# Up projections in pairs on the two row halves of the array

## The chip, the cores and the metric

The kernel runs on one core of one Trainium2 chip. The metric is the device time of one execution in microseconds (us). Before the change it is 1231.79 us, the median of three runs (1231.46 to 1232.13). TensorE multiplies matrices, VectorE and ScalarE do the elementwise work, GpSimd (POOL) helps, SyncE (SP) issues the transfers.

## The reference

The model takes two images of 32 channels and 128 x 128 points and two texts of 32 tokens, and makes 2 x 288 tokens of width 192 from them. It has five parts: a tokenizer with two layers on the images, one linear attention, one mixture of 8 experts, a stack of 8 transformer layers, and a second mixture of 8 experts. The change is in the stack. One of its layers, for each batch item:

```python
out = out + _msa(_layernorm(out, ln1_g[l], ln1_b[l]), qw[l], qb[l], kw[l], kb[l], vw[l], vb[l])
h = _layernorm(out, ln2_g[l], ln2_b[l])
h = jax.nn.gelu(h @ w1[l].T + b1[l], approximate=False)
out = out + (h @ w2[l].T + b2[l])
```

The attention has 12 heads of width 16 over 288 tokens. `h @ w1[l].T` goes from 192 to 768 columns: this is the up projection. `h @ w2[l].T` goes back: the down projection. All of it is fp32.

## The kernel before, in words

**Tiling.** A batch item has 288 tokens in three tiles of 96. The width 192 lies on partitions as a chunk of 128 rows and a chunk of 64 rows. The hidden width 768 is six blocks of 128. For the up projection, `two_chunks` (line 684, matmul on line 687) runs two matmuls per block m into one PSUM bank: 128 rows of `w1` against 128 rows of `xT`, then the second chunk, whose rows 64 to 127 are zeros in both operands, so that it too is a matmul of 128 rows. The zeros are written once by GpSimd at the start. Two banks (`SIDE` + m % 2, banks 6 and 7) take turns, so block m waits for the GELU of block m - 2.

**Order.** The order of the work on every engine is written out by hand in `half` (line 1172) and is the same for all engines; each engine has a class that does its share of each step (`Tensor`, `Scalar`, `Pool`, `Vector`, `Sync`). One call of `half` does the attention of one batch item and, in the gaps, the MLP and the next layer's query, key and value projections of the other item. A layer is two halves. There are 16 halves: 15 of them hold an MLP of the other item and 15 a projection; the first projection (`project`) and the last MLP (`mlp`) stand alone.

The first phase of a half has 18 row steps u. TensorE computes the scores of two heads for one tile of queries (`row`, line 1372, two matmuls), and VectorE takes their negated maxima (line 1605). Two pairs of banks take turns, so row u waits for the maxima of row u - 2. Between the row steps stand, for the other item: at u = 0 and 1 the end of its attention and the statistics of its second normalization, at u = 3 ten warming matmuls on constants (`warm`, line 1427) and the normalization itself (`apply`, line 1566), at u = 4 the turn of the normalized tiles (`turn`, line 1336, into banks 6 and 7, from where ScalarE scales and shifts them into `xT`, line 1467), from u = 6 to 11 one up projection block each, followed by ScalarE's GELU (line 1501), and from u = 13 on six steps of down projection (line 1446). At u = 12 the maxima are turned (`shift`, line 1383, bank 5).

The second phase has nine steps k: the scores once more in turned form (line 1399), the exponentials on ScalarE (line 1494), the weighing of the values (`weigh`, line 1413: four matmuls on four column parts of 32), and in between the next projection of the other item: its `apply`, its `turn` (line 1336 too, two chunks of 96 rows), VectorE's scaling into `pT` (line 1574), a split into high and low parts, and the query, key and value matmuls.

**Turns.** `turn` uses TensorE's transposes. An older helper for the mixtures, `turn_twice` (matmul on line 845), does its turn with plain matmuls against the identity and writes the second chunk twice, to partitions 0 to 63 and 64 to 127.

**Transfers.** SP loads `w1` in two transfers (128 rows and 64 rows), `w2`, the projection weights and the small vectors once per layer, at the end of a layer's second half (`load_mlp`, `load_project`). The second mixture uses the same `w1` and loads rows 64 to 127 with a third transfer of the same 64 rows.

The functions that the diff touches:

## Time and profile before

| | us |
|---|---|
| median of three runs | 1231.79 |
| the profiled execution | 1231.48 |
| its span, first to last instruction | 1229.8 |
| TensorE matmuls busy | 1051.8 (86%) |
| TensorE weight loads busy | 820.3 (67%) |
| VectorE busy | 748.7 (61%) |
| ScalarE busy | 531.7 (43%) |
| GpSimd busy | 102.4 (8%) |

The mean granted TensorE clock is 0.92 of full speed. Busy shares are means over stages with different limits; what a stage is worth is read from its own stretch. An fp32 matmul leaves two records in the trace, an fp32r matmul or a transpose one. A record of a matmul runs from its dispatch to its modelled end, so records that follow each other overlap. The layers run from about 327 to 1024 us of the span.

### The profile page before, as it was taken

What the parts mean: (1) busy time and instruction counts of PE and PEld (TensorE: products, weight loads), DVE (VectorE), ACT (ScalarE), POOL (GpSimd) and SP (SyncE); (2) the same over time, 40 slices, a digit from 0 to 9 for tenths busy, and PEclk for the clock granted to TensorE, in tenths of its full rate; (3) what the DMA queues carried; (4) which work ended last, traced back from release to release, by engine and by line L of the source; (5) the groups of instructions that cost most, each with busy time, mean ns of one, the idle gap of its engine ahead of it and who ended that gap; (6) DMA issues with size and microseconds to landing.
All of it is one profiled execution on the core that took longest, in us unless ns stands there. A gap on an engine that the chain in (4) does not pass through costs nothing.

```text
span 1229.8 us, 20963 instructions
## 1 busy us (share of the span) xinstructions
PE 1051.8 (86%) x7384; PEld 820.3 (67%) x7384; DVE 748.7 (61%) x1758; ACT 531.7 (43%) x934; POOL 102.4 (8%) x144
## 2 busy tenths in 40 slices
PE   5887836999589899999999999999999975399998
PEld 2665516989547566667766676667667745299998
DVE  0765358666666657666666666666666624655664
ACT  0452102544224554455455545553554442065663
POOL 2001045000000101010100010010101000000000
PEclk9898756999859999999999999999999986599999
DMA  9200001222012121131031021301310302022230
GB/s 339 61 1 1 1 0 36 71 70 70 8 36 55 44 51 45 43 94 41 3 94 44 26 68 43 94 12 32 94 44 0 85 1 71 1 65 70 64 90 14
DMA packets 36126, 64.06 MB, mean 52 GB/s; under 512 B 7000, under 2 KB 22080, under 8 KB 35328
## 3 DMA queue, kind: packets, MB, share of 16 engines
q1 hardware_dynamic: 36096, 63.68, 18.5%
q8 instruction: 17, 0.28, 0.1%
q14 instruction: 13, 0.11, 0.0%
HBM read 41.77 MB, written 0.44 MB: 34 GB/s over the span
## 4 chain that ended last, share of the span: by engine, by line
PE 73%; DVE 14%; ACT 6%; issue 5%; DMA 1%; POOL 1%; ACTq 0%; SPq 0%; POOLq 0%; DVEq 0%
PE bank L687 11%; PE bank L856 10%; PE bank L1446 8%; PE bank L1399 7%; PE bank L1413 6%; PE bank L1762 6%; PE bank L1372 5%; PE bank L911 3%; ACT probs L1494 3%; PE bank L1349 2%; PE bank L1336 2%; DVE minus_max L1605 2%; DVE xn L185 2%; PE bank L1420 2%; PE bank L329 1%
## 5 line engine op out<-in xcount | busy, mean ns | idle before, releaser
L1605 DVE TENSOR_REDUCE minus_max<-bank 96x2 fp32r<-96x576 f32 x288 | 211.8, 749 | 71.6 <-PE bank L1372 69.3
L1494 ACT ACTIVATE probs<-bank 96x576 f32<-96x576 f32 x288 | 170.4, 642 | 59.1 <-PE bank L1399 55.0
L1372 PE MATMUL bank<-qk_stack 127*96 127x288 f32 x576 | 163.8, 371 | 9.3 <-DVE minus_max L1605 7.0
L1399 PE MATMUL bank<-qk_stack 128*96 128x288 f32 x576 | 121.5, 323 | 24.1 <-ACT probs L1494 23.1
L1399 PEld LDWEIGHTS bank<-qk_stack 128*96 128x96 f32 x576 | 74.8, 164 | 84.8 <-ACT probs L1494 77.2
L687 PE MATMUL bank<-xT,w 128*128 128x288 f32 x384 | 113.3, 420 | 6.7 <-ACT xT L1467 6.7
L1372 PEld LDWEIGHTS bank<-qk_stack 127*96 127x96 f32 x576 | 86.5, 169 | 47.6 <-DVE minus_max L1605 27.4
L1446 PE MATMUL bank<-w,hidT 128*96 128x192 f32 x576 | 110.1, 328 | 0.7 <-ACT hidT L1501 0.7
L1413 PE MATMUL bank<-probs,v_ext 128*32 128x288 f32 x1152 | 100.7, 422 | 2.2 <-ACT probs L1494 0.4
L1446 PEld LDWEIGHTS bank<-w,hidT 128*96 128x96 f32 x576 | 89.1, 162 | 3.9 <-issue 2.8
L687 PEld LDWEIGHTS bank<-xT,w 128*128 128x128 f32 x384 | 69.4, 196 | 22.8 <-issue 6.9
L1501 ACT ACTIVATE hidT<-bank,m_cols 128x288 f32<-128x288 f32 x96 | 48.1, 501 | 83.4 <-PE bank L687 83.4
L1762 PE MATMUL bank<-down_parts,hid_parts 128*96 128x192 f32 x576 | 80.4, 255 | 3.0 <-DVE hid_low L1849 2.8
L1762 PEld LDWEIGHTS bank<-down_parts,hid_parts 128*96 128x96 f32 x576 | 72.8, 162 | 5.8 <-DVE hid_low L1849 5.7
L1762 PE MATMUL bank<-down_parts,hid_low 128*96 128x192 f32 x288 | 72.8, 253 | 0.0
L1467 ACT ACTIVATE xT<-bank,m_cols 128x288 f32<-128x288 f32 (+1 forms) x32 | 17.1, 583 | 98.3 <-PE bank L1336 98.3
L1519 POOL TENSOR_TENSOR veps<-mv,eps 128x3 f32<-128x3 f32 x32 | 6.2, 195 | 605.4 <-DVE mv L1560 605.4
L856 PE MATMUL bank<-xA_parts,up_parts 128*128 128x288 f32 x288 | 55.7, 303 | 0.0
L856 PE MATMUL bank<-xA_parts,gate_up_parts 128*128 128x288 f32 x288 | 55.6, 302 | 0.0
L911 PE MATMUL bank<-down_parts,hid_parts 128*96 128x192 f32 x432 | 44.3, 257 | 9.1 <-DVE hid_parts L989 8.5
L1487 ACT ACTIVATE shift_rows<-bank 6x288 fp32r<-6x288 f32 x32 | 12.6, 392 | 89.0 <-PE bank L1383 89.0
L911 PEld LDWEIGHTS bank<-down_parts,hid_parts 128*96 128x96 f32 x432 | 40.8, 162 | 12.0 <-DVE hid_parts L989 10.2
(267 smaller groups left out, 1830.0 us busy)
## 6 DMA issues: line engine op xcount, KB each, us to landing
qk_stack<-qk_parts SPq DMA_DIRECT2D x96, 216.0 KB, 3.6
w<-in_w SPq DMA_DIRECT2D x16, 576.0 KB, 4.5
w<-in_w_a SPq DMA_DIRECT2D x16, 384.0 KB, 4.1
w<-in_w_b SPq DMA_DIRECT2D x24, 192.0 KB, 3.9
patches<-in_patches SPq DMA_DIRECT2D x4, 1024.0 KB, 10.1
gate_up_w<-in_gate_up_a SPq DMA_DIRECT2D x8, 384.0 KB, 3.3
gate_up_w<-in_gate_up_b SPq DMA_DIRECT2D x16, 192.0 KB, 4.2
down_w<-in_down SPq DMA_DIRECT2D x8, 288.0 KB, 4.0
```

The costliest lines, as they stand in the source:

```text
L185: nc.vector.tensor_scalar(dst(i), src(i), mv[0:r, i, 0:1], rstd[0:r, i:i + 1], ALU.subtract, ALU.mult).then_inc(normed, 1)
L687: last = nc.tensor.matmul(out_ap, lhs(c), rhs(c), start=(c == 0), stop=(c == 1))
L856: last = nc.tensor.matmul(out_ap, w, x, start=(k == 0), stop=(k == len(passes) - 1))
L911: last = nc.tensor.matmul(bank[0:TILE, 6 + i % 2, 0:D], hid_parts[:, x * F1C + c, b, tokens], down_parts[:, w, c, :], start=(c == 0 and x ...
L1372: last = nc.tensor.matmul(bank[0:TILE, 2 * (u % 2) + r, 0:TOK], qk_stack[0:SHIFT_ROW, b, 2 * g + r, 0, j * TILE:(j + 1) * TILE], qk_stack[ ...
L1399: last = nc.tensor.matmul(bank[0:TILE, 2 * (u % 2) + r, 0:TOK], qk_stack[:, b, 2 * g + r, 1, t * TILE:(t + 1) * TILE], qk_stack[:, b, 2 * ...
L1413: last = nc.tensor.matmul(bank[32 * r:32 * r + 32, 4 + quad % 2, 0:TOK], v_ext[:, b * NT + t, 4 * quad + r, :], probs[:, (2 * k + r // 2) ...
L1446: last = nc.tensor.matmul(bank[0:TILE, SIDE + j % 2, 0:D], hidT[:, c, j * TILE:(j + 1) * TILE], w2[:, c, :], start=(c == 0), stop=(c == ML ...
L1494: nc.scalar.activation(probs[0:TILE, u % 4, :, :], bank[0:TILE, 2 * (u % 2):2 * (u % 2) + 2, 0:TOK], ACT.Exp, scale=float(DH) ** -0.5).the ...
L1501: nc.scalar.activation(hidT[:, m, :], bank[:, SIDE + m % 2, 0:TOK], ACT.Gelu, bias=m_cols[:, M_B1 + m:M_B1 + m + 1]).then_inc(gelu_ready[b ...
L1605: nc.vector.tensor_reduce(minus_max[:, j, 2 * g:2 * g + 2], bank[0:TILE, 2 * (u % 2):2 * (u % 2) + 2, 0:TOK], AX.X, ALU.max, negate=True). ...
L1762: last = nc.tensor.matmul(bank[0:TILE, TILE_BANKS[i], 0:D], x[:, c, b, tokens], down2_parts[:, w, c, :], start=(c == 0 and x is hid_parts ...
```

## The change: what it does

Blocks are done in pairs, at u = 6, 8 and 10, each pair in two banks of its own (6 and 7, 4 and 5, 6 and 7). A pair is four matmuls: the first chunk of both blocks on 128 rows, then the second chunk of the one block on rows 0 to 63 and of the other on rows 64 to 127. So the last 64 rows of `w1` and of `xT` lie on both partition halves: SP loads those weights twice, the turn writes its second chunk twice (with plain matmuls against the identity in place of transposes, in the query projection's turn too), and the scale and shift columns of that chunk are laid out twice. GpSimd no longer clears `w1`. A pair waits for the GELU that read its banks; `shift`, which writes bank 5, waits for the GELU of block 3. The third transfer of the second mixture moves into `load_w1`.

```diff
--- before.py
+++ after.py
@@ -1113,6 +1113,7 @@
         QUERY_AT = 3
         DOWNS = 2 * NT
         SIDE = 6
+        UP_BANK = (6, 7, 4, 5, 6, 7)
         WARM = 10
 
         class Steps:
@@ -1252,7 +1253,8 @@
 
         def load_w1(sp, n):
             sp.dma_start(w1[:, 0, :], one("w1_a", n)).then_inc(w1_in, 16)
-            sp.dma_start(w1[0:64, 1, :], one("w1_b", n)).then_inc(w1_in, 16)
+            for r in (0, 64):
+                sp.dma_start(w1[r:r + 64, 1, :], one("w1_b", n)).then_inc(w1_in, 16)
 
         def load_w2(sp, n):
             sp.dma_start(w2[:, :, :].rearrange("p c n -> p (c n)"), one("w2", n)).then_inc(w2_in, 16)
@@ -1318,11 +1320,9 @@
             load_w1(sp, n + 1)
             sp.wait_ge(down_done1[1], n * NT + NT)
             load_w2(sp, n + 1)
-            sp.dma_start(w1[64:128, 1, :], a["w1_b"][n + 1]).then_inc(w1_in, 16)
             with sp.Fori(0, E2 - 1) as e:
                 sp.wait_ge(w_lo, e * 2 + 2 * E1 + 1)
                 load_w1(sp, e + LAYERS + 1)
-                sp.dma_start(w1[64:128, 1, :], one("w1_b", e + LAYERS + 1)).then_inc(w1_in, 16)
                 sp.wait_ge(w_lo, e * 2 + 2 * E1 + 2)
                 load_w2(sp, e + LAYERS + 1)
 
@@ -1333,9 +1333,10 @@
                     for j in range(NT):
                         pe.wait_ge(l_normed[b], (2 * n + second) * NT + j + 1)
                         for c in range(2):
-                            last = nc.tensor.transpose(bank[0:chunks[c], SIDE + c, j * TILE:(j + 1) * TILE],
-                                                       xn[:, b * NT + j, c * chunks[0]:c * chunks[0] + chunks[c]],
-                                                       ident[0:TILE, 0:TILE])
+                            for r in (0, 64) if second and c else (0,):
+                                last = nc.tensor.matmul(bank[r:r + chunks[c], SIDE + c, j * TILE:(j + 1) * TILE],
+                                                        xn[:, b * NT + j, c * chunks[0]:c * chunks[0] + chunks[c]],
+                                                        ident[0:TILE, 0:TILE], start=True, stop=True)
                             if j == NT - 1:
                                 last.then_inc(l_turned[b], 1)
 
@@ -1377,6 +1378,8 @@
 
                 def shift(self, b, n, c):
                     pe.wait_ge(row_taken[b], n * ROWS + (c + 1) * ROWS // 2)
+                    if c == 0 and (b == 1 or not isinstance(n, int)):
+                        pe.wait_ge(gelu_ready[1 - b], (n if b else n - 1) * MLPC + 4)
                     if c == 1:
                         pe.wait_ge(shift_copied[b], 2 * n + 1)
                     for j in range(NT):
@@ -1428,12 +1431,19 @@
 
                 def up(self, b, n, m):
                     if m == 0:
-                        pe.wait_ge(w1_in, n * 32 + 32)
+                        pe.wait_ge(w1_in, n * 48 + 48)
                         pe.wait_ge(xT_up[b], 2 * n + 2)
-                    if m >= 2:
-                        pe.wait_ge(gelu_ready[b], n * MLPC + m - 1)
-                    two_chunks(bank[:, SIDE + m % 2, 0:TOK], lambda c: w1[:, c, m * 128:(m + 1) * 128],
-                               lambda c: xT[:, c, b, :]).then_inc(up_done1[b], 1)
+                    if m % 2:
+                        return
+                    if m >= 4:
+                        pe.wait_ge(gelu_ready[b], n * MLPC + m - 2)
+                    for k in range(2):
+                        nc.tensor.matmul(bank[:, UP_BANK[m + k], 0:TOK], w1[:, 0, (m + k) * 128:(m + k + 1) * 128], xT[:, 0, b, :],
+                                         start=True, stop=False)
+                    for k in range(2):
+                        half_rows = slice(64 * k, 64 * k + 64)
+                        nc.tensor.matmul(bank[:, UP_BANK[m + k], 0:TOK], w1[half_rows, 1, (m + k) * 128:(m + k + 1) * 128],
+                                         xT[half_rows, 1, b, :], start=False, stop=True).then_inc(up_done1[b], 1)
 
                 def down(self, b, n, k):
                     j, second = divmod(k, 2)
@@ -1462,10 +1472,9 @@
                         nc.scalar.activation(table_carrier[:, :], eps5[0:1, 0:1], ACT.Gelu)
                         act.wait_ge(l_mvec_in, n * 32 + 32)
                         for c in range(2):
-                            r = CH[c]
                             act.wait_ge(l_turned[b], 4 * n + 2 + c + 1)
-                            nc.scalar.activation(xT[0:r, c, b, :], bank[0:r, SIDE + c, 0:TOK], ACT.Identity,
-                                                 scale=m_cols[0:r, c:c + 1], bias=m_cols[0:r, 2 + c:3 + c]).then_inc(xT_up[b], 1)
+                            nc.scalar.activation(xT[:, c, b, :], bank[:, SIDE + c, 0:TOK], ACT.Identity,
+                                                 scale=m_cols[:, c:c + 1], bias=m_cols[:, 2 + c:3 + c]).then_inc(xT_up[b], 1)
 
                 def weight_parts(self, n):
                     act.wait_ge(l_qkv_in, n * 16 + 16)
@@ -1498,7 +1507,7 @@
                     if m == 0:
                         act.wait_ge(l_mvec_in, n * 32 + 32)
                     act.wait_ge(up_done1[b], n * MLPC + m + 1)
-                    nc.scalar.activation(hidT[:, m, :], bank[:, SIDE + m % 2, 0:TOK], ACT.Gelu,
+                    nc.scalar.activation(hidT[:, m, :], bank[:, UP_BANK[m], 0:TOK], ACT.Gelu,
                                          bias=m_cols[:, M_B1 + m:M_B1 + m + 1]).then_inc(gelu_ready[b], 1)
                     if m == MLPC - 1:
                         nc.scalar.activation(table_carrier[:, :], eps5[0:1, 0:1], ACT.Exp)
@@ -1770,7 +1779,7 @@
                     act.wait_ge(w2_in, (e + LAYERS) * 16 + 16)
                     nc.scalar.activation(down2_parts[:, 0, :, :], w2[:, :, :], ACT.Copy).then_inc(w_hi, 1)
                 else:
-                    act.wait_ge(w1_in, e * 48 + LAYERS * 32 + 48)
+                    act.wait_ge(w1_in, e * 48 + LAYERS * 48 + 48)
                     nc.scalar.activation(up2_parts[:, 0, :, :], w1[:, :, :], ACT.Copy).then_inc(w_hi, 1)
 
             def high(e, k):
@@ -1930,7 +1939,7 @@
         def _(pool):
 
 
-            for w in (a_w, router_w, w1, gate2_w):
+            for w in (a_w, router_w, gate2_w):
                 nc.gpsimd.memset(w[64:128, 1, :], 0.0)
             nc.gpsimd.memset(xT[64:128, 1, :, :], 0.0).then_inc(pool_const, 1)
             pool.wait_ge(pool_const, 1)
@@ -2037,9 +2046,11 @@
     p["qkv"] = blocks.reshape(LAYERS, HALF, -1)
     half = lambda v: [col(v[k:k + HALF]) for k in range(0, v.size, HALF)]
     apart = lambda l: [col(f(f"L1_attn_{n}b")[l, GROUPS * c:GROUPS * (c + 1)].T.reshape(-1)) for c in range(2) for n in "qk"]
+    twice = lambda v: [col(v[:128]), col(np.tile(v[128:], 2))]
     per_layer = lambda of: np.stack([np.concatenate(of(l), 1) for l in range(LAYERS)])
     p["p_cols"] = per_layer(lambda l: half(f("L1_attn_ln1_g")[l]) + half(f("L1_attn_ln1_b")[l]) + apart(l))
-    p["m_cols"] = per_layer(lambda l: [c for n in ("ln2_g", "ln2_b", "b1") for c in cut(f("L1_attn_" + n)[l])])
+    p["m_cols"] = per_layer(lambda l: [c for n in ("ln2_g", "ln2_b") for c in twice(f("L1_attn_" + n)[l])]
+                            + cut(f("L1_attn_b1")[l]))
     p["p_row"] = f("L1_attn_vb").reshape(LAYERS, 1, D)
     p["m_row"] = f("L1_attn_b2").reshape(LAYERS, 1, D)
     first = np.concatenate([f("L1_attn_w1").transpose(0, 2, 1), f("L1_ffn_w1")])
```

## Rows read from the trace of the kernel before

**Rows 1.** The page's costliest groups: count, busy us, mean ns, idle before, releaser
```profile
L1605 DVE TENSOR_REDUCE minus_max<-bank 96x2 fp32r<-96x576 f32 x288 | 211.8, 749 | 71.6 <-PE bank L1372 69.3
...
L687 PE MATMUL bank<-xT,w 128*128 128x288 f32 x384 | 113.3, 420 | 6.7 <-ACT xT L1467 6.7
```

**Rows 2.** Chain of waits, first phase of one half: start us, us, what
```profile
467.44 0.90 PE bank L1336 x5
...
468.85 0.59 ACT xT L1467
...
469.48 1.24 PE bank L687 x4
470.71 0.27 PE bank L1372 x2
470.98 0.97 PE bank L687 x4
```

**Rows 3.** Windows, from first up to first down: busy (count), clock, DMA share
```profile
469.48:477.49 8.01, 8.01 (x42) 6.38 (x42) 4.70 (x7) 3.04 (x7) 0.00 (x0) 1.00 0.00 0
```

**Rows 4.** Timeline, VectorE in that stretch: start, us, line, [idle before <-releaser]
```profile
472.25 0.75 DVE L1605 TENSOR_REDUCE minus_max<-bank 96x2 fp32r<-96x576 f32 x1 [0.48 <-PE bank L1372]
```

**Rows 5.** Chain of waits, second phase of that half
```profile
495.98 0.62 PE bank L1413 x8
496.60 0.70 PE bank L1399 x4
```

**Rows 6.** First attention's projection: its timeline row, its window with the clock
```profile
153.60 10.67 PE L687 MATMUL bank<-a_proj_w,a_attT 128*96 128x192 f32 x24
...
153.60:164.00 10.40, 10.40 (x25) 4.71 (x24) 1.75 (x5) 2.35 (x3) 0.00 (x0) 0.50 0.00 0
```

**Rows 7.** Groups by shape, the two kinds of turn
```profile
L1336 PE MATMUL bank<-ident,xn 96*128 96x96 f32 x48 | 14.3, 307 | 11.0 <-DVE xn L1566 11.0
L1336 PE MATMUL bank<-ident,xn 96*64 96x96 f32 x48 | 12.1, 254 | 0.0
...
L845 PE MATMUL bank<-ident,xn 96*64 96x96 f32 x48 | 4.9, 377 | 0.0
```

**Rows 8.** Turn of the first mixture: weight loads in the timeline, and its window
```profile
194.40 0.94 PEld L845 LDWEIGHTS bank<-ident,xn 96*64 96x64 f32 x12 [0.17 <-issue]
...
195.56 1.36 PEld L845 LDWEIGHTS bank<-ident,xn 96*128 96x128 f32 x6 [0.22 <-issue]
...
193.70:198.40 4.70, 4.59 (x32) 3.73 (x32) 3.75 (x7) 1.31 (x3) 4.70 (x5) 0.50 0.00 0
```

**Rows 9.** Timeline, normalization ahead of the turn
```profile
467.01 0.95 DVE L1566 TENSOR_SCALAR xn<-R,mv,rstd 96x192 f32<-96x192 f32 x3
```

**Rows 10.** Chain of waits, turn of the query projection
```profile
489.00 0.56 PE bank L1336 x5
...
490.08 0.58 DVE pT L1574
```

**Rows 11.** Transfers at a layer's end: issue, us to landing, window with DMA share
```profile
458.95 0.55 SPq L1255 DMA_DIRECT2D w<-in_w_b  x1
...
w<-in_w_b SPq DMA_DIRECT2D x24, 192.0 KB, 3.9
...
463.00:465.00 2.00, 1.65 (x13) 1.39 (x13) 1.90 (x6) 0.00 (x0) 0.00 (x0) 1.00 0.98 287
```

**Rows 12.** Timeline of the start, GpSimd
```profile
1.36 0.73 POOL L1934 MEMSET w<- 64x768 f32 x1
```

**Rows 13.** Timeline, the first query turn and the last up projections
```profile
330.85 1.17 PE L1336 MATMUL bank<-ident,xn 96*96 96x96 f32 x6 [9.43 <-DVE xn L1566]
...
1007.98 8.43 PE L687 MATMUL bank<-xT,w 128*128 128x288 f32 x24 [1.15 <-ACT xT L1467]
```

**Rows 14.** Another half: window from its first up, its first down projection
```profile
927.45:937.90 10.45, 10.45 (x46) 8.22 (x47) 5.35 (x8) 3.85 (x7) 0.00 (x0) 0.84 0.00 0
...
937.19 1.02 PE L1446 MATMUL bank<-w,hidT 128*96 128x192 f32 x5
```

## The prediction

> **What bounds the kernel now.** I read the page's costliest groups first, then the chain of waits through one layer, then the stretches that the chain names. The groups [rows 1] show two candidates in the attention layers: VectorE's row maxima (749 ns each, 288 of them) and TensorE's up projections (line 687, 384 records). Each fp32 matmul leaves two records, so these are 192 matmuls: 8 layers, 2 batch items, 6 hidden blocks, 2 chunks. The chain [rows 2] settles which is on the path. In one half it runs through VectorE's normalization, TensorE's turn (line 1336), ScalarE's xT, and then, without a break, through TensorE: 0.97 us of up projection, 0.27 us of row scores, six times, then the down projections. The window of that stretch [rows 3] has TensorE busy 8.01 of 8.01 us at full clock, VectorE 4.70. So there TensorE sets the time, and VectorE waits 0.48 us before each maximum [rows 4]. A microsecond saved or lost between the turn and the down projections passes to the end: the 15 halves that hold an up projection follow each other in series.
>
> **The up projections.** Four records take 0.97 us, so one matmul takes 0.485. Per half, twelve full-height matmuls become six full and six of 64 rows. If the 64-row ones run two at a time, the stretch holds 6 + 3 of 0.485 instead of 12: -1.455 us. The trace of before has no pair on the two row halves; it has pairs and quadruples on column parts. Line 1413 does four matmuls on four column parts in 0.62 us [rows 5], where one alone needs 0.485 and four in a row 1.94, in fp32 as here. So I take the pair as concurrent, with 0 as the other end.
>
> **What the switching costs.** The same rows price it. The four cost 0.62 - 0.485 = 0.135 us beyond one matmul, and the four records behind them (line 1399) take 0.70 where the same length needs 2 x 0.27 = 0.54 [rows 2]: 0.16 more. Going into the divided array and back therefore costs about 0.30 us. A change in row height shows too: the projection of the first attention alternates chunks of 128 and 64 rows, and its 24 records take 10.67 us at half clock [rows 6], 0.44 each; 192 columns need at half clock some 0.33 by the up projection's own rate (0.97/4 x 192/288 x 2). That is 0.11 per record, 0.23 per change of height, 0.46 per round trip at half clock. At full clock the bounds are 0.23 (all of it scales) and 0.46 (none does). Going back and forth with weights of 128 columns instead of 32 I estimate at 0.38, and three round trips per half at +1.14 (0.7 to 1.4). Net for the up projections: -0.31 us per half.
>
> The Trainium skill ("TensorE: Matmul & The Clock Gate", Part 3: Packing small matmuls — row/col tiling) says a packed group spans one matmul's duration plus some 4 ns for each further tile. Line 1413's 0.62 us against 0.485 does not agree with that once the way in and out is counted. By that rule alone, with nothing else growing, the estimate would be 1231.5 - 16 x 1.455 = 1208; it appears below as part of a rival.
>
> **Row 13.** Now an up projection stands behind every row score from 6 to 11, and VectorE's maximum of row u runs beside it. In the change, pairs stand behind rows 6, 8 and 10, and nothing behind 11 but row 12 and the shift. Row 13 uses row 11's banks again and waits for its maximum: 0.04 us to start, 0.75 of work, 0.04 to signal, and 0.27 for weights and first results, as the first up projection shows that follows a wait (1.24 against 0.97 [rows 2]): 1.10. TensorE has only row 12 and the shift to put beside that, 0.27 + 0.16. The wait is new: +0.65 us (0 if the maximum starts earlier than I count). Queued behind row 13 are all down projections, and the whole second phase behind these. The waits that the diff adds itself (shift on the fourth GELU, up on the GELU two blocks back) are for work finished more than 1 us before; nothing.
>
> **The turn before the up projection.** Six transposes become nine plain matmuls. The record counts [rows 7] give the price of this: line 1336 has one record per transpose (48 of each form for 16 x 3), line 845, which already does the doubled turn with plain matmuls, two per matmul (48 records for 24). Its timeline [rows 8], at half clock, gives 1.16 us for the twelve records of the 64-column parts and 1.53 for six of 128 columns, each with one switch. With 0.16 per pass of 96 columns, side by side two and two, the first leaves 0.20 for a switch, the second 0.22 per record. At full clock: chunk 0 takes 2 x 0.11, chunk 1 2 x 0.08. In line 845 all tiles of a chunk go together; in the change each tile does chunk 0, then chunk 1, so the array is divided and joined again for each of the three tiles: 0.22 + 0.16 + 0.30 = 0.68 us per tile. The last tile's chunk 0 is ready at 2 x 0.68 + 0.22 + 0.08 = 1.66 us after the first starts. Now the three normalizations take 0.95 us [rows 9], so the third ends some 0.63 after the first, and its transposes need 0.14: 0.77. The xT activations start 0.9 us later, and up with them: +0.9 per half. TensorE's other work there (rows 5 and 6) does not cover it; it waits with them. Lower bound +0.4, if dividing costs nothing.
>
> **The turn before the query projection.** It becomes plain matmuls as well: twelve records instead of six. Five records precede the first chunk's signal now, ten after; at 0.08 each +0.41 us. The chain [rows 10] passes through just this turn, VectorE's pT and the split on ScalarE, which stands ahead of the next exponential, and TensorE waits for that. So it is on the path in 15 halves; 0 is the other end.
>
> **What costs nothing.** The last 64 rows of the weights are loaded twice, 192 KB more per layer. At the end of a layer the DMA engines are full [rows 11], so all behind it on SP's queue (vectors, w2, next qkv) lands some 0.7 us later. The weights land 3.9 us after an issue at about 459, up starts at 469.5: over 5 us of cover. Without it the price would be those 0.7 per layer. The removed memset (0.73 us, POOL, at 1.4 us [rows 12]) lies beside the first patch loads. xT on 128 partitions instead of 64 is as long.
>
> **The sum.** Per half: -0.31 + 0.65 + 0.9 + 0.41 = +1.65; 15 halves +24.8. Outside them: the first query turn at half speed (1.17 us for its six [rows 13]), +0.8; the last MLP, which stands alone and partly at half clock (8.43 us [rows 13]), +1.9 for its turn and -0.8 for its pairs. Together +26.7 on the profiled execution's 1231.5 (span 1229.8 and 1.7 around it; the median of three is 1231.8): **1258 us**, slower.
>
> **Rivals.**
> - *The halves don't run side by side* (the change doesn't do what it says). For it: no row-half pair in this trace. Against: column parts in fp32 do [rows 5, 8]. Price: the 1.455 is not saved, 16 times, +23: 1281. 9%.
> - *The clock.* In one half of the 15 the stretch behind the turn is granted 0.84 [rows 14], and up takes 9.74 us instead of 8.01: +1.7. Before it TensorE waits for xT, and that wait grows by 0.9. If eight more halves fall so, +14: 1272. Against: the turn's own matmuls fill part of the longer wait. 14%.
> - *No change.* The array is divided and joined at no cost (weights loaded during the drain). Then up -1.455 + 0.65, turn +0.4, query turn +0.41: 0.0 per half, 1232. For it: the 0.30 is read next to ScalarE's exponentials. Against: it stands without these too [rows 6, 8]. 6%.
> - *Faster.* The round trip costs under 0.14 us, place: the pairs, and the maximum of row 11 is done in time. Then the pairs' -1.455 outweighs 0.4 + 0.41 from that point on; at zero -0.65 per half, 1222, and 1208 if the turns hide too. For it: TensorE idles before up and in the second phase, so longer turns could partly fit. Against: they end in the signal that others wait for. 9%.
> - *The forecast*, 62%, with its own range of 1246 to 1268 from the bounds of switch and wait.
>
> Range for 8 in 10: 1240 to 1276; below lie the no-change and faster cases, above nearly the whole first rival. A measurement of this kernel tells 0.2% from no change. Faster 0.09, same 0.06, slower 0.85.
>
> **What would show it.** Line 1336 with 480 records instead of 192; in its timeline 0.6 to 0.7 us per tile; xT 0.9 us later after xn. The up window from 8.0 to some 8.3 us with TensorE no longer busy throughout: a gap ahead of row 13 that ends on minus_max. The two 64-row matmuls of a pair starting within 0.02 us of each other (wrong if 0.24 or more apart), with a gap of about 0.1 us ahead of them and behind them. A layer of 86.5 us instead of 83.3. The forecast is wrong if the layer is shorter than 84 us, or if the turn's matmuls follow each other without gaps.

## The result, and the profile after

The changed kernel takes 1275.08 us (median of four, 1273.64 to 1275.64) against 1231.62 for the kernel before: a ratio of 1.0352, with an interval of 1.0334 to 1.037. It is slower, and by more than was forecast: 1258 was expected, and the measured time lies just below the upper end of the stated range (1276). The profiled execution took 1273.64 us with a span of 1271.9, that is 42.2 us more than the 1231.48 of the profiled execution before.

The page's lines that answer to [rows 1], first the clock by slices; a group's columns are count, busy us, mean ns, idle before, releaser:

```profile
PEclk9898757999679999999999999999999987589999
...
L1614 DVE TENSOR_REDUCE minus_max<-bank 96x2 fp32r<-96x576 f32 x288 | 208.0, 748 | 105.4 <-PE bank L1373 104.6
...
L1337 PE MATMUL bank<-ident,xn 96*64 96x96 f32 (+2 forms) x480 | 57.6, 281 | 20.8 <-DVE xn L1575 20.8
...
L1441 PE MATMUL bank<-xT,w 128*128 128x288 f32 x192 | 70.8, 501 | 1.2 <-ACT xT L1476 1.1
```

Line 1337, the turn, has 480 records where line 1336 had 192. The full-height up matmuls (line 1441) are 192 records, half of the 384 of before. Their mean of 501 ns is higher than the 420 of [rows 1], though one takes 0.24 us in a stretch at full clock (below): part of them run at a lower clock. VectorE waits 105.4 us ahead of its maxima instead of 71.6. The clock by slices shows none of this: in the stretch of the layers a 9 stands for 90% or more, and 40 slices are too coarse.

**One half at full clock.** The chain of waits through the stretch that [rows 2] showed, here in a half of the other batch item (start us, us, what):

```profile
429.78 1.89 PE bank L1337 x14
431.75 1.08 ACT xT L1476 x2
432.97 1.21 PE bank L1441 x4
434.18 0.69 PE bank L1445 x4
434.86 0.70 PE bank L1373 x4
435.57 0.97 PE bank L1441 x4
...
439.59 0.45 PE bank L1373 x2
440.06 0.77 DVE minus_max L1614
440.86 0.51 PE bank L1373 x2
```

The halves of the two batch items differ a little in the kernel before, so this half is compared with one of the same item. First the kernel before, then the changed one: xn to first up, then first up to first down; and the latter in a later half of the changed kernel (busy time and count of each engine, clock, DMA share):

```profile
425.17:427.79 2.62, 1.74 (x10) 0.99 (x11) 2.55 (x7) 1.07 (x2) 1.41 (x1) 1.00 0.00 0
427.79:435.87 8.08, 8.07 (x41) 6.38 (x42) 4.64 (x7) 3.12 (x7) 0.00 (x0) 1.00 0.00 0
```

```profile
429.35:432.97 3.62, 2.89 (x22) 2.03 (x23) 2.14 (x6) 1.07 (x2) 1.40 (x1) 1.00 0.02 5
...
432.97:441.21 8.24, 7.79 (x42) 4.95 (x43) 4.89 (x8) 3.36 (x7) 0.00 (x0) 1.00 0.00 0
...
476.41:485.61 9.20, 8.76 (x43) 5.37 (x43) 5.17 (x8) 3.37 (x7) 0.00 (x0) 0.88 0.00 0
```

At full clock the up stretch takes 8.24 us instead of 8.08, and the stretch from the start of xn to the first up 3.62 instead of 2.62. For the item of [rows 2, 3, 9] the first half of the loop gives 8.27 instead of 8.01, and 3.47 instead of 2.47. In the chain, VectorE's maximum now stands ahead of row 13 (440.06). The last window is the up stretch one half later: 9.20 us, 0.93 longer than the 8.27 of the same item at full clock, at a granted clock of 0.88.

**The halves, one by one.** The ten warming matmuls (line 1427 before, 1430 after) are issued once in each of the 15 halves. From the first record to the last are 14 halves and one group of these matmuls, some 2 us that are alike in the kernels compared here; this stretch is called the loop below. The line's own view, before and then after:

```profile
L1427 PE MATMUL bank<-ones,ident x300: 272/275/277, 380.6 to 967.3; 128*128 128x128 f32 x150
```

```profile
L1430 PE MATMUL bank<-ones,ident x300: 272/275/277, 383.1 to 1004.3; 128*128 128x128 f32 x150
```

586.7 us became 621.2: +34.5 of the 42.2. Of the rest 2.5 lie ahead of the first record and 5.1 behind the last. Windows over one half each, of the changed kernel, show what happened in between (columns as above):

```profile
383.40:426.60 43.20, 39.97 (x295) 28.07 (x295) 27.11 (x66) 20.81 (x39) 3.50 (x5) 1.00 0.12 32
426.60:470.00 43.40, 39.93 (x296) 28.06 (x295) 26.69 (x65) 20.62 (x38) 3.51 (x5) 1.00 0.24 61
470.00:514.40 44.40, 41.30 (x297) 29.07 (x296) 27.19 (x66) 20.80 (x39) 3.49 (x5) 0.96 0.17 42
514.40:558.80 44.40, 41.32 (x296) 29.00 (x295) 26.71 (x65) 20.50 (x38) 3.50 (x5) 0.96 0.24 60
```

The same 295 to 297 matmul records take 43.2 and 43.4 us in the first two halves, at full clock, and 44.4 in the next two at 0.96. All later halves are like the third and fourth: the first record's starts lie 44.3 to 44.4 us apart to the end. Before, a half took 41.5 to 41.8 us, and one of them 43.4 (the half of [rows 14]). So two costs stand beside each other: +1.67 per half at full clock (43.3 against 41.63), and +1.06 in 13 halves for the clock.

Where TensorE falls to half clock, in the chain of the third half:

```profile
473.18 2.22 PE bank L1337 x18
475.40 1.21 PE bank L1373 x4
476.61 1.92 PE bank L1441 x4
478.53 0.75 PE bank L1445 x4
```

The turn still takes 2.22 us for its 18 records (2.19 in the timeline of the half at full clock); the row scores behind it take 1.21 (0.70 above) and the first two up matmuls 1.92 (1.21 above). Then 0.75 and 0.69 follow as at full clock. The fall begins at the end of the turn and is over after the first up matmuls, in 13 halves at the same place.

**The falls come at even distances.** A stretch of 1 us laid over the start of a fall has a mean clock of 0.61: full clock (2.4 GHz) for about the first fifth, half clock (1.2 GHz) behind it. Such stretches 44.37 us apart show the same start in the changed kernel, up to the last fall in the loop (963.10:964.10, 0.61):

```profile
475.00:476.00 1.00, 1.00 (x8) 0.85 (x8) 0.00 (x0) 0.91 (x2) 0.18 (x1) 0.61 0.00 0
519.37:520.37 1.00, 1.00 (x8) 0.88 (x8) 0.00 (x0) 0.90 (x2) 0.20 (x1) 0.61 0.00 0
```

The same distance comes back below in kernels whose undisturbed halves have other lengths.

### The profile page after: what moved, and what is told of

The parts are those of the page before. It is cut to its first block, busy times and chain, and to the rows that moved or that the text cites. A ratio compares the mean times of both kernels' runs of the same rounds, so it can differ in the third digit from the quotient of the medians.

```text
span 1271.9 us, 21547 instructions
## 1 busy us (share of the span) xinstructions
PE 1093.0 (86%) x7672; PEld 833.1 (66%) x7672; DVE 745.2 (59%) x1758; ACT 526.2 (41%) x934; POOL 101.5 (8%) x143
## 4 chain that ended last, share of the span: by engine, by line
PE 75%; DVE 14%; ACT 5%; issue 4%; DMA 1%; POOL 1%; ACTq 0%; SPq 0%; POOLq 0%; DVEq 0%
PE bank L856 10%; PE bank L1402 7%; PE bank L1456 7%; PE bank L1373 6%; PE bank L1416 6%; PE bank L1771 5%; PE bank L1441 5%; PE bank L1337 4%; PE bank L911 3%; DVE minus_max L1614 3%; PE bank L1445 3%; PE bank L687 3%; ACT probs L1503 2%; PE bank L1350 2%; DVE xn L185 2%
## 5 line engine op out<-in xcount | busy, mean ns | idle before, releaser
L1614 DVE TENSOR_REDUCE minus_max<-bank 96x2 fp32r<-96x576 f32 x288 | 208.0, 748 | 105.4 <-PE bank L1373 104.6
L1373 PE MATMUL bank<-qk_stack 127*96 127x288 f32 x576 | 143.3, 354 | 16.7 <-DVE minus_max L1614 14.6
L1373 PEld LDWEIGHTS bank<-qk_stack 127*96 127x96 f32 x576 | 84.0, 176 | 60.1 <-DVE minus_max L1614 43.4
L1510 ACT ACTIVATE hidT<-bank,m_cols 128x288 f32<-128x288 f32 x96 | 42.8, 497 | 96.1 <-PE bank L1445 96.1
L1771 PEld LDWEIGHTS bank<-down_parts,hid_parts 128*96 128x96 f32 x576 | 72.8, 162 | 5.8 <-DVE hid_low L1858 5.6
L1337 PE MATMUL bank<-ident,xn 96*64 96x96 f32 (+2 forms) x480 | 57.6, 281 | 20.8 <-DVE xn L1575 20.8
L1441 PE MATMUL bank<-xT,w 128*128 128x288 f32 x192 | 70.8, 501 | 1.2 <-ACT xT L1476 1.1
L1337 PEld LDWEIGHTS bank<-ident,xn 96*64 96x64 f32 (+2 forms) x480 | 43.1, 163 | 41.2 <-DVE xn L1575 21.6
L1476 ACT ACTIVATE xT<-bank,m_cols 128x288 f32<-128x288 f32 x32 | 17.2, 586 | 115.4 <-PE bank L1337 115.4
L911 PE MATMUL bank<-down_parts,hid_parts 128*96 128x192 f32 x432 | 44.3, 257 | 9.1 <-DVE hid_parts L989 8.6
```

The lines of the kernel that those rows point to most:

```text
L911: last = nc.tensor.matmul(bank[0:TILE, 6 + i % 2, 0:D], hid_parts[:, x * F1C + c, b, tokens], down_parts[:, w, c, :], start=(c == 0 and x ...
L1337: last = nc.tensor.matmul(bank[r:r + chunks[c], SIDE + c, j * TILE:(j + 1) * TILE], xn[:, b * NT + j, c * chunks[0]:c * chunks[0] + chunks ...
L1373: last = nc.tensor.matmul(bank[0:TILE, 2 * (u % 2) + r, 0:TOK], qk_stack[0:SHIFT_ROW, b, 2 * g + r, 0, j * TILE:(j + 1) * TILE], qk_stack[ ...
L1441: nc.tensor.matmul(bank[:, UP_BANK[m + k], 0:TOK], w1[:, 0, (m + k) * 128:(m + k + 1) * 128], xT[:, 0, b, :], start=True, stop=False)
L1510: nc.scalar.activation(hidT[:, m, :], bank[:, UP_BANK[m], 0:TOK], ACT.Gelu, bias=m_cols[:, M_B1 + m:M_B1 + m + 1]).then_inc(gelu_ready[b], 1)
L1614: nc.vector.tensor_reduce(minus_max[:, j, 2 * g:2 * g + 2], bank[0:TILE, 2 * (u % 2):2 * (u % 2) + 2, 0:TOK], AX.X, ALU.max, negate=True). ...
```

## The experiments

Two theories were put against each other at first. In short: by A the half clock is a cost beside the others, which stays as it is, and what an edit saves in a half is gained; by B the fall hangs on the half, so that it stays, and holds the length, until enough is taken away, and then goes altogether. From the second set on, B1 puts the fall down to the stretch of little work between normalization and up, B2 to the length of the half.

**Only the query turn back to transposes** (changed kernel otherwise):

```
+                            if not second:
+                                last = nc.tensor.transpose(bank[0:HALF, SIDE + c, ...], xn[...], ident[0:TILE, 0:TILE])
+                            else:
                                 ...the matmuls of the change
```

> Only the query projection's turn goes back to transposes; the turn before the up projection stays. In the changed kernel the halves took 43.2 and 43.4 us until the clock began to fall in every half, then 44.36 each. Direct gain: 0.41 us in 15 halves, 6.5 with the first turn. Theory A (the fall adds a fixed 1.05 us per half): 1275 - 6.5 = 1268. Theory B (the fall fills each half up to 44.36 us as long as the half without it lies between some 42.7 and 44.36, since a fall under the up projections can cost up to 1.7): an undisturbed half is 42.9, so the halves stay at 44.36 and the time at 1273 to 1275.

Measured: 1268.56 us (ratio 1.0295, 1.0269 to 1.0322), 6.5 less than the changed kernel. The total is the one that A gives. The loop says otherwise; the warming line of this kernel:

```profile
L1434 PE MATMUL bank<-ones,ident x300: 272/275/277, 379.6 to 1000.6; 128*128 128x128 f32 x150
```

The loop takes 621.0 us, 0.2 less than in the changed kernel. By the starts of this line's records, the two halves that had no fall took 42.7 instead of 43.3, so the query turn did become shorter; those with a fall still come to 44.1 to 44.4, and one in which the half clock lasted twice as long to 45.9. The falls begin 44.37 us apart here too (windows 427.96:428.96, 472.33:473.33 and 516.70:517.70 have a clock of 0.60 to 0.61, and so has 605.45:606.45, behind the later half without a fall). The two profiled executions are 5.2 us apart: 3.5 lie ahead of the loop (379.6 against 383.1) and 1.5 behind it. Of the 3.5 the first query turn can explain about 1 (its twelve records took 2.21 us in the changed kernel, its six transposes 1.17 before); 2.2 arose before the layers begin (202.0 against 204.2 at the first mixture's first expert), which the edit does not touch. In the loop it is B that holds, and the total alone would have picked the wrong theory.

**Only the turn ahead of the up projection by chunks**: all three tiles of chunk 0, then all of chunk 1, so that the array is divided once and not three times.

```
-                    for j in range(NT):
-                        pe.wait_ge(l_normed[b], (2 * n + second) * NT + j + 1)
-                        for c in range(2):
+                    for c in range(2):
+                        for j in range(NT):
+                            if c == 0:
+                                pe.wait_ge(l_normed[b], (2 * n + second) * NT + j + 1)
```

> Only the order in the turn before the up projection changes: the three tiles' first chunk, then the three tiles' second chunk on both column parts, so the array is divided and joined once instead of three times. My step on the turn (each tile pays the round trip): xT starts some 0.8 to 0.9 us earlier, an undisturbed half is 42.4 to 42.5 instead of 43.3. Theory A (a fixed 1.05 us of half clock per half): 1275 - 13 = 1262. Theory B (fills halves up to 44.36 if they lie above 42.7): the halves get free of it, 1275 - 13 - 13 = 1249. If the round trips are not the cost of the turn: no change, 1275.

Measured: 1244.64 us (1.0105, 1.0077 to 1.0132). The turn in the timeline, and then the window of one half:

```profile
427.25 1.69 PE L1347 MATMUL bank<-ident,xn 96*128 96x96 f32 x18 [0.47 <-DVE xn L1584]
```

```profile
420.00:462.50 42.50, 39.15 (x297) 27.94 (x293) 26.45 (x64) 20.54 (x38) 3.51 (x5) 1.00 0.15 37
```

The 18 records take 1.69 us instead of 2.19: two round trips of the array less, 0.25 each. The half falls to 42.5 to 42.6, and no half loses its clock any more: the loop takes 597.9 us (381.3 to 979.2). B again, by some 17 us against A. Of the 30 us gained, 23 lie in the 14 halves of the loop: 14 x 0.75 = 10.5 by the shorter turn, the rest by the falls that are gone.

**Both edits:**

> Both edits: query turn with transposes, and the other turn chunk by chunk. Undisturbed half 42.0 to 42.1. Theory A (fixed 1.05 us of half clock per half): 1275 - 6.5 - 13 = 1255. Theory B: free of the fall, 1275 - 6.5 - 13 - 13 = 1242.

Measured: 1238.79 us (1.0052, 1.0036 to 1.0068). The half takes 42.1 us, 0.46 less than with the chunks alone. Now the query turn's saving passes whole to the end: without a fall the halves add up as the prediction reckoned. What stays against before is 0.5 per half.

**Both halves of a pair on the same row half**: nothing can run side by side. Both row halves hold the same 64 rows of weights and of xT, so the work and its data are the same.

```
-                        half_rows = slice(64 * k, 64 * k + 64)
+                        half_rows = slice(0, 64)
```

> Both 64-row matmuls of a pair use rows 0 to 63 of weights and input (the same values lie there, so the output is the reference's): they can't run side by side. If the pair on two row halves is concurrent, each pair gets 0.485 us longer, 1.455 per half: an undisturbed half is 44.75. Theory A (fixed 1.05 of half clock per half): 1275 + 23 = 1298. Theory B (the fall fills up to 44.36 only): the halves are past that, the fall comes only here and there, 1275 - 13 + 23 = 1285. If the pairs were not concurrent: 1275.

Measured: 1346.48 us (1.0907, 1.0868 to 1.0947). Timelines of one pair, first on two row halves (the changed kernel), then on one:

```profile
434.11 0.76 PE L1445 MATMUL bank<-xT,w 64*128 64x288 f32 x4
```

```profile
398.81 1.23 PE L1445 MATMUL bank<-xT,w 64*128 64x288 f32 x4
```

0.76 against 1.23: the two matmuls of a pair do run side by side, and that is worth 0.47 us, about the 0.485 of one matmul. The total misses both theories by far. Three pairs are 1.4 us per half, 23 us in all; the kernel is 71 us longer than the changed one. Windows over the first two halves of the loop:

```profile
382.31:430.10 47.79, 44.55 (x295) 31.02 (x294) 27.10 (x66) 21.11 (x39) 3.50 (x5) 0.93 0.11 29
430.10:481.24 51.14, 47.64 (x295) 32.68 (x294) 26.69 (x65) 20.94 (x38) 3.51 (x5) 0.87 0.20 50
```

With the same 295 matmul records a half lasts 47.8 us at a mean clock of 0.93, or 51.0 to 51.1 at 0.87: the half clock lasts twice or four times as long as in a half of the changed kernel (44.4 at 0.96). Why it does with matmuls of 64 rows in a row is open.

**The wait of row 13.** On the kernel with both edits, the full-height matmuls go one behind each of rows 6 to 11 again, and a pair behind rows 7, 9 and 11; then something stands again between row 11 and row 13.

```
-        UP_BANK = (6, 7, 4, 5, 6, 7)
+        UP_BANK = (4, 7, 5, 6, 4, 7)
-                    if m % 2:
-                        return
+                    nc.tensor.matmul(bank[:, UP_BANK[m], 0:TOK], w1[:, 0, ...], ...)
+                    for k in {1: (0, 1), 3: (2, 3), 5: (4, 5)}.get(m, ()):
                         ...the 64-row matmul of block k on row half k % 2
...
-                        pe.wait_ge(gelu_ready[b], n * MLPC + MLPC)
+                    if k < 2:
+                        pe.wait_ge(gelu_ready[b], n * MLPC + 2 * k + 4)
```

The last lines let the first down projection start after four GELUs instead of six.

> On the version with both turns mended (1238.8 us, halves of 42.08): the full-height matmuls of a pair stand behind two row steps, the two 64-row ones behind the second, so that row 12 and row 13 have a pair's work ahead of them; the first down projections wait for four GELUs instead of six; the blocks' banks are 4, 7, 5, 6, 4, 7. My step on row 13 (a new wait of 0.65 us per half): it goes, halves of 41.4 to 41.5, 1238.8 - 9.7 = 1229, a little below the kernel before. If the wait only moves to another place (row 12, or the down projections behind the last GELU): 1239.

Measured: 1227.54 us (0.9968, 0.9955 to 0.9982). The warming line:

```profile
L1438 PE MATMUL bank<-ones,ident x300: 272/275/277, 380.3 to 963.3; 128*128 128x128 f32 x150
```

583.0 us against 591.5 with both edits: 0.61 per half, for the 0.65 that the prediction gave this wait. In the chain, row 13 follows the shift at once, with no minus_max between them:

```profile
435.02 0.14 PE bank L1394 x3
435.16 0.31 PE bank L1381 x2
```

From the first up to row 13 are 7.30 us instead of 7.89, to the first down 7.61 instead of 8.23. The earlier start of the down projection is part of this: the last two GELUs end at 435.51, the first down begins at 435.30, so with the old wait some 0.2 of the gain, by estimate, would have been lost again. The kernel is now faster than before, by 0.3%.

**Two visits instead of three**: the pairs of blocks 0 to 3 together behind row 9, those of 4 and 5 behind row 11; and chunk 0 of the turn as transposes again.

```
+                            if c == 0:
+                                last = nc.tensor.transpose(bank[0:128, SIDE, ...], xn[:, b * NT + j, 0:128], ...)
-                    for k in {1: (0, 1), 3: (2, 3), 5: (4, 5)}.get(m, ()):
+                    for k in {3: (0, 1, 2, 3), 5: (4, 5)}.get(m, ()):
```

> As the last one, and the 64-row matmuls of blocks 0 to 3 in one go behind row 9, those of 4 and 5 behind row 11: two round trips of the array instead of three, and transposes for the first chunk of the turn. My step on the switching (0.38 us per round trip): -0.38 per half, and some -0.1 for the transposes: halves of 40.9 to 41.0, 1222, faster than the kernel before by 10. If a switch costs nothing: 1228.

Measured: 1219.29 us (0.9898, 0.9881 to 0.9915), the fastest here, 1% below the kernel before; the half goes from 41.49 to 40.96 us. Its chain, from the first up on:

```profile
427.59 0.72 PE bank L1449 x2
...
430.10 0.48 PE bank L1449 x2
430.59 1.17 PE bank L1452 x8
431.76 0.44 PE bank L1384 x2
...
433.43 0.69 PE bank L1452 x4
```

Two pairs together take 1.17, two apart 2 x 0.69 = 1.38, and the way back is paid once less (0.44 against 0.27 for a row behind a full matmul): 0.38 of the 0.53 per half for the round trip that is gone; the rest lies in the turn with its transposes. From the first up at 427.59 to the first down, which starts at 434.83, are 7.24 us, where 8.08 stood in the same item's half of the kernel before. All halves keep full clock.

**Three more matmuls ahead of the up projection, on the changed kernel** (three of 128x128 behind the turn, which fill the wait for xT):

```
+                    if u == UP_AT:
+                        s.warm_more(b, n)
...
+                def warm_more(self, b, n):
+                    for k in range(3):
+                        nc.tensor.matmul(bank[:, 4, 0:128], ident[:, :], ones[:, :], start=True, stop=True)
```

> The changed kernel with three more matmuls on constants (0.24 us each) ahead of the up projection, where TensorE waits some 0.5 us for xT. Theory B1 (the half clock comes from too little work between the turn and the up projection): it goes, halves of 43.4 to 43.6, 1262 to 1266. Theory B2 (a half of between 42.7 and 44.36 us is drawn to 44.36 whatever TensorE does): 1275.

Measured: 1271.33 us (1.0319, 1.0292 to 1.0347). Windows over two halves, and then the warming line:

```profile
433.00:476.40 43.40, 40.23 (x300) 28.61 (x300) 26.57 (x65) 20.56 (x39) 3.49 (x5) 1.00 0.28 72
...
520.00:565.00 45.00, 41.92 (x298) 29.68 (x298) 26.29 (x64) 20.49 (x38) 3.49 (x5) 0.96 0.26 69
```

```profile
L1433 PE MATMUL bank<-ones,ident x300: 272/275/277, 383.1 to 1004.7; 128*128 128x128 f32 x150
```

Neither theory is met. The filling takes the fall out of about half of the halves, which B2 did not foresee: they take 43.4 us, those with a fall 45.0. Yet the loop takes 621.6, as without the filling (621.2), which B1 did not foresee. The falls begin 44.37 us apart, or twice that where one is left out. One starts at 563.9; 44.37 later there is none, and after as much again there is one:

```profile
608.09:609.09 1.00, 1.00 (x12) 0.69 (x10) 0.14 (x1) 0.08 (x1) 1.00 (x1) 1.00 0.00 0
652.47:653.47 1.00, 1.00 (x8) 0.89 (x5) 0.12 (x1) 0.98 (x2) 0.00 (x0) 0.60 0.00 0
```

So the distance is not the length of a half: here no half lasts 44.4.

**A longer half without gaps**, on the kernel with both edits: 15 warming matmuls instead of 10.

```
-        WARM = 10
+        WARM = 15
```

> The version with both turns mended (1238.8 us, halves of 42.08, no half clock in them) with fifteen warming matmuls instead of ten, ahead of the turn: 1.2 us of work, 0.47 of it in TensorE's wait for the normalization, so halves of 42.8, a length at which the changed kernel's halves were drawn to 44.36. Theory B1 (too little work draws the half clock): halves stay at 42.8, 1250. Theory B2 (the length draws it): 44.36, 1272.

Measured: 1238.73 us (1.005, 1.0027 to 1.0072): nothing moved, the halves are 42.1 as before the edit. The five matmuls, 1.1 us, were hidden whole ahead of the turn, where TensorE otherwise waits for VectorE's normalization, tile by tile: counted from the first warming matmul, the turn starts at 3.62 us instead of 3.46 and is done at 5.13 instead of 5.15. So the run says nothing on the clock. It was put again with the work at a place that is on the path: **five matmuls ahead of the up projection**, on the same kernel (the code as in the filling, with five for three).

> The version with both turns mended (1238.8 us, halves of 42.08, without half clock in the layers) with five matmuls on constants (0.24 us each) right ahead of the first pair: some 0.1 to 0.2 us of it fits into TensorE's wait there, so halves of 43.1, in the length at which the changed kernel fell to half clock in every half, but by work and not by gaps. Theory B1 (little work between the normalization and the up projection draws the half clock): halves of 43.1 without it, 1254. Theory B2 (the length draws it): 44.36 or a mix of 43.1 and 44.7, 1270.

Measured: 1249.14 us (1.0139, 1.0122 to 1.0156). The window of one half:

```profile
467.00:510.00 43.00, 39.82 (x300) 28.60 (x299) 27.16 (x66) 20.93 (x39) 3.50 (x5) 1.00 0.17 43
```

The halves take 42.9 us, and none loses its clock. The kernel with only the query turn put back fell in halves of 42.7. So the length of a half alone is not what makes it fall: B2 goes as a cause, and what is done between normalization and up remains.

**The turns alone**: the kernel before, with the `turn` of the changed kernel and nothing else of the change (both copies of the last 64 rows are turned, the second is not used).

```
-                            last = nc.tensor.transpose(bank[0:chunks[c], SIDE + c, ...], xn[...], ident[0:TILE, 0:TILE])
+                            for r in (0, 64) if second and c else (0,):
+                                last = nc.tensor.matmul(bank[r:r + chunks[c], SIDE + c, ...], xn[...], ident[...], start=True, stop=True)
```

> The kernel before with the changed kernel's two turns alone (plain matmuls, second chunk written twice, tile by tile); the up projection is that of before, so the copy on partitions 64 to 127 is not read. My steps: +0.9 (measured in the changed kernel: 1.05 to 1.15) and +0.41 per half, so halves of 41.6 + 1.5 = 43.1. Without half clock: 1231.8 + 23 = 1255. Theory B1: the turn has the same gaps as in the changed kernel, so the half clock comes in most halves, 1265 to 1273. If the turns' longer work hides in TensorE's idle time: 1232.

Measured: 1270.92 us (1.0313, 1.0295 to 1.0332), 39 of the 43 us of the whole change. Windows over two halves, and then the warming line:

```profile
425.00:468.30 43.30, 40.27 (x293) 29.58 (x293) 26.93 (x65) 20.93 (x38) 3.50 (x5) 1.00 0.22 55
469.30:513.70 44.40, 41.75 (x295) 30.48 (x295) 27.32 (x66) 21.12 (x39) 3.49 (x5) 0.96 0.14 35
```

```profile
L1428 PE MATMUL bank<-ones,ident x300: 272/275/275, 382.7 to 1003.9; 128*128 128x128 f32 x150
```

The falls are there without any pair, from the third half on, and the loop takes 621.2 us, exactly as long as with the pairs; the falls begin 44.37 us apart again (windows 474.86:475.86, 519.24:520.24 and 962.97:963.97, clock 0.60 to 0.61). The turns bring the falls, and since they stayed with the query turn put back and went with the order by chunks, it is the turn ahead of the up projection, tile by tile, that does.

## Why the prediction was right or wrong

**The bound was read right.** What was added between normalization, up and down passed to the end; the experiments that shortened that stretch by 0.6 and 0.5 us shortened the half by as much.

**The up pairs: right, mechanism and size.** At full clock two blocks take 0.97 + 0.69 + 0.70 us in the chain, where two times 0.97 + 0.27 stood [rows 2]: 2.36 against 2.48, so -0.36 for three where -0.31 was put. The pairs run side by side. The two matmuls that open a pair start together, in the timeline of the changed kernel:

```profile
433.77 0.41 PE L1441 MATMUL bank<-xT,w 128*128 128x288 f32 x1
434.11 0.51 PE L1445 MATMUL bank<-xT,w 64*128 64x288 f32 x2
```

Both at 434.11. From the last full-height matmul to them are 0.34 us, where two full ones follow each other in 0.24 (0.97/4): the gap of 0.1 ahead of the pair that was forecast. The Trainium skill ("TensorEngine Tiling (Array Packing)", Key Properties) says that a change of the tiling mode drains TensorE; this gap agrees, and so does the 0.16 us that the rows behind a pair lose. A round trip comes to (0.69 - 0.485) + (0.70 - 0.54) = 0.37; 0.38 was estimated, from column parts.

**Row 13: right.** The up stretch became 0.16 us longer for the one item (8.24 against 8.08) and 0.26 for the other in spite of the pairs, so 0.52 to 0.62 went into the wait (0.65 forecast), and it ends on minus_max as foreseen. Placing a pair behind row 11, with the earlier start of the down projection, gave 0.61 back.

**The turn ahead of up: mechanism right, term a little too small.** 0.9 was put, 1.0 measured for both items (3.62 against 2.62, 3.47 against 2.47). The 0.68 per tile came out as 2.19/3 = 0.73, and the first xT starts 1.97 us behind the turn's first matmul (429.78 to 431.75) where it started 0.98 behind it (425.61 to 426.59): +0.99.

**The query turn: right.** Ten records ahead of the signal take 1.03 us in the chain, where five took 0.56 [rows 10]: 0.47 for 0.41.

```profile
452.55 1.03 PE bank L1337 x10
```

**The half at full clock** grew by 1.67 us where the sum had +1.65. The terms as measured, -0.36, +0.52 to 0.62, +1.0 and +0.47, come to 1.63 to 1.73. That the sum is so close is partly luck: two terms too small (the turns, 0.1 and 0.06) and two that came out lower (the pairs and row 13) nearly cancel. A layer was to grow from 83.3 to 86.5 us: the two halves at full clock make 86.6, all later layers 88.7.

**The clock: the step that failed.** It stood as a rival of 14%, priced at 1.7 for eight halves; the forecast held it at none. 13 halves of 15 fell, at 1.06 each: some 13.8 us, of which 1.7 go off because the half that fell before [rows 14] is among them. The argument against it, that the turn's own matmuls fill part of the longer wait, was wrong: the turns alone bring the fall. The rival's words fit what happened but for the count and the price, which were both off and by luck made about the same sum (14 and 12). The measured time lies within the stated range only because the range was drawn wide enough to hold this rival; the forecast's own range ended at 1268.

**Outside the halves: too small.** The first query turn cost 2.21 us for its twelve records against 1.17 [rows 13], +1.04 where +0.8 stood. The last MLP, from its turn to its first down, was to cost 1.1: its up stretch did not shrink. The timeline of the changed kernel:

```profile
1044.76 3.65 PE L1337 MATMUL bank<-ident,xn 96*128 96x96 f32 x18 [3.97 <-DVE xn L1575]
1049.20 2.26 PE L1441 MATMUL bank<-xT,w 128*128 128x288 f32 x4 [0.80 <-ACT xT L1476]
...
1058.83 6.06 PE L1456 MATMUL bank<-w,hidT 128*96 128x192 f32 x36 [1.07 <-ACT hidT L1510]
```

From first up to first down are 9.63 us, 9.11 before (1007.98 to 1017.09). Of these 0.52, 0.39 come from the last two blocks, which now reach ScalarE together, so that its two GELUs stand behind each other; the up matmuls themselves take 8.56 instead of 8.43, and the pairs' saving does not show because more of them run at half clock (mean clock 0.63 over them instead of 0.72). With the turn's 2.07 (its signal after 3.14 instead of 1.07; 1.9 forecast) that is +2.6. Another 0.9 lie in the very start, which the change does not touch: the convolution took 16.74 us instead of 15.90 in these two executions.

Put together: 25 us for the 15 halves, 12 for the clock, 2.6 and 1.0 for the last MLP and the first query turn, 0.9 for the start: 41.5 of 42.2.

**What stays open.** In four kernels whose halves, undisturbed, take 42.7, 43.0 to 43.3, 43.3 and 43.4 us, the loop takes 621.0, 621.2, 621.2 and 621.6, some 44.2 per half, whether most of the halves fall or half of them. In all four the falls begin 44.37 us apart or, where one is left out, twice that. So the falls keep their own step, whatever the half would take, and while they last the loop goes with it: a fall costs 1.06 us where the undisturbed half is 43.3 and some 1.65 where it is 42.7, and a saving of half a microsecond buys nothing in the loop. What sets this step, and what in the turn by tiles tips the clock, the gaps between its short matmuls or the longer wait behind them, these runs don't separate.

## What to carry to other kernels

Each visit to a divided array had a price here of some 0.37 us, paid on the way in and on the way back, so collect the small tiles and go there seldom. With three visits per turn and three per up projection the change lost 3.5%. With one and two, with transposes back where no second copy is needed, and with work put back into row 13's wait, it won 1.0%; by the medians, the turn by chunks gave 30 us of the 56 between the two (13 of them the falls, within the loop), the query turn 6, the wait 11, and the last step with its two edits 8. Before work is taken out of a stretch, look at which wait it covered, and leave something in its place. Where a change touches a stretch with little TensorE work in a loop, look at the granted clock of that stretch in every pass: a total that agrees with a theory can come from somewhere else than the theory says.

## What the runs showed of the hardware

- A clock that is granted in full in the kernel before (14 of 15 halves) fell to its half in 13 of 15 halves at the same place, 1.06 us each time, once the turn there held 18 short records instead of 6.
- In four kernels such falls began 44.37 us apart, or twice that, though their undisturbed halves took from 42.7 to 43.4 us; work saved in a half then bought nothing until the falls were gone.
- Two 64-row fp32 matmuls on the two row halves took 0.76 us in their four records, on one row half 1.23. The Trainium skill ("TensorE: Matmul & The Clock Gate", Part 3: Packing small matmuls — row/col tiling) puts the starts of packed matmuls some 4 ns apart; the trace agrees as far as its hundredths go (both at 434.11).
